# A fused transformer block on eight cores: expert tiles placed part by part, less beside VectorE's search, probabilities in the first half of a step

## What was changed

An expert tile is no longer one slot that all engines walk alike. Its parts (up, linear, product, tanh, weigh, down) are placed one by one in the order of each engine, with three or four buffers where there were two. VectorE keeps, for chunks 0 to 2, the maximum of the logits and the top two; the rest of norm and routing goes to ScalarE, GpSimd and TensorE (the residual is added by matmuls with the identity), and so do the gate rows, most of the first layer norm's scaling and the sums of the outputs. The expert biases come from a bfloat16 matmul of three parts, so that ScalarE evacuates a hidden tile with one copy of 384 columns. The router weights are split into three bfloat16 parts. In steps 6 to 15 the remaining three tiles of the step before are taken in the first two quarters of a step. WORK gets three buffers and LEFT two. Filler matmuls around the norm and routing of chunks 0 to 2 go.

```diff
+LINEAR = 4
+HIDDEN = 3
+PARTS = 3
...
-SLOTS = FT + 3
-SLOTS_IN = {7: (0, 0, 0, 2), 8: (1, 1, 1, 1), 9: (1, 0, 0, 0), 10: (1, 1, 2, 1), 11: (1, 1, 1, 3), 12: (1, 2, 2, 1), 13: (1, 4, 0, 1), 14: (1, 0, 1, 4), 15: (2, 2, 0, 1)}
-SLOTS_LATE = (2, 1, 1, 0, 1, 0, 2)
...
-KEEP_BUSY = {('c', 0): 6, ('x', 0): 1, ('h', 0): 3, ('k', 0): 2, ('hidden', 2): 5, ('norm', 2): 8, ('hidden', 1): 4, ('hidden', 0): 4, ('hidden', 3): 3, ('out', 3): 2, ('norm', 3): 3, ('route', 0): 5, ('rows', 0): 3, ('route', 1): 3, ('rows', 1): 3, ('t', 0): 3, ('t1', 0): 2, ('t2', 0): 2, ('s3', 0): 1, ('s5', 0): 1, ('s9', 0): 2, ('s10', 0): 2, ('s11', 0): 2, ('scores', 13): 1, ('scores', 14): 1, ('scores', 15): 1, ('scores', 16): 1, ('scores', 17): 1, ('scores', 18): 1, ('scores', 19): 1, ('scores', 20): 1, ('scores', 21): 1, ('scores', 22): 1, ('scores', 23): 1, ('scores', 24): 1, ('scores', 25): 1, ('scores', 26): 1, ('scores', 27): 1}
+KEEP_BUSY = {('c', 0): 6, ('x', 0): 1, ('h', 0): 3, ('k', 0): 2, ('out', 3): 2, ('norm', 3): 3, ('hidden', 3): 3, ('t', 0): 3, ('t1', 0): 2, ('t2', 0): 2, ('s3', 0): 1, ('s5', 0): 1, ('s9', 0): 2, ('s10', 0): 2, ('s11', 0): 2, ('scores', 13): 1, ('scores', 14): 1, ('scores', 15): 1, ('scores', 16): 1, ('scores', 17): 1, ('scores', 18): 1, ('scores', 19): 1, ('scores', 20): 1, ('scores', 21): 1, ('scores', 22): 1, ('scores', 23): 1, ('scores', 24): 1, ('scores', 25): 1, ('scores', 26): 1, ('scores', 27): 1}
...
-CHUNK_WORK = {(5, 2): (('project', 0),), (6, 0): (('root', 0),), (6, 3): (('norm', 0),), (7, 0): (('router', 0),), (9, 1): (('project', 1),), (9, 3): (('root', 1),), (10, 1): (('norm', 1),), (10, 3): (('router', 1),), (13, 1): (('project', 2),), (13, 2): (('root', 2),), (14, 0): (('norm', 2),), (14, 1): (('router', 2),), (15, 1): (('gather', 12), ('gather', 13)), (15, 3): (('gather', 14),)}
...
-BESIDE = {1: ((4, 'inputs', 0),), 6: ((22, 'norm', 0),), 7: ((4, 'scale', 0), (19, 'logits', 0), (30, 'route', 0)), 9: ((29, 'norm', 1),), 10: ((8, 'scale', 1),), 11: ((0, 'logits', 1), (17, 'route', 1)), 12: ((9, 'finish', 0),), 14: ((0, 'norm', 2), (9, 'scale', 2), (13, 'logits', 2), (16, 'route', 2), (29, 'finish', 1))}
...
+PLACED = {
+    "PE": {
+        (3, 1): "bias", (5, 8): "project0", (5, 20): "norm0", (7, 0): "rows0", (7, 12): "up", (7, 17): "up", (7, 19): "up",
...
+        (14, 4): "up down up up up", (14, 5): "down down", (14, 15): "up down up down up up gather13 down", (15, 2): "down",
+        (15, 4): "down up up down up up down up", (15, 5): "down", (15, 15): "up down gather14 down down down",
+        (16, 1): "down down",
+    },
...
+    "ACT": {
+        (2, 20): "bias", (5, 8): "project0 lift0", (5, 9): "square0", (5, 20): "norm0", (6, 0): "router0", (7, 0): "rows0",
...
+        (14, 10): "tanh tanh linear linear", (14, 12): "linear finish1 linear tanh tanh tanh",
+        (14, 16): "linear linear tanh tanh tanh linear linear linear", (15, 10): "tanh tanh tanh linear",
+        (15, 12): "linear linear tanh", (15, 16): "tanh", (15, 21): "tanh",
...
+    "POOL": {
+        (1, 18): "zero1 zero2", (2, 18): "bias zero3", (3, 18): "gates", (4, 18): "attention",
+        (5, 21): "spread2 sel lift0 experts0 root0 experts1", (6, 13): "router0 spread3 pick0", (7, 13): "product",
...
+        (15, 11): "product product product weigh weigh weigh product product product weigh weigh weigh product product product weigh",
+        (16, 8): "weigh weigh product product product weigh weigh weigh",
...
+BESIDE = {6: ((18, 'logits', 0), (31, 'route', 0)), 9: ((9, 'logits', 1), (17, 'route', 1)), 12: ((31, 'logits', 2),), 13: ((5, 'route', 2),)}
...
+PROBS_EARLY = (6, 7, 8, 9, 10, 11, 12, 13, 14, 15)
...
 def probs_at(st, k):
+    if st in PROBS_EARLY:
+        return [(st - 1, x) for x in ((1, 2), (3,), (), ())[k]] + ([(st, 0)] if k == TILES - 1 else [])
+    return probs_evenly(st, k)
...
+def shares(H):
+    yield "probs", H
+    yield "left", H
+    if H % TILES:
+        yield "weighed", H - 1
...
+def ordered(engine, st):
+    placed = PLACED[engine]
+    at = 0
+    for piece in pieces(st):
+        yield from named(placed.get((st, at), ""))
+        yield piece
+        at += 1
+    yield from named(placed.get((st, at), ""))
...
-        WORK = sb("WORK", [P, TURNS, TILES, N])
+        WORK = sb("WORK", [P, DEEP, TILES, N])
         SHIFT = sb("SHIFT", [P, DEEP, TILES, N])
-        LEFT = sb("LEFT", [P, DEEP, TILES, N], BF16)
+        LEFT = sb("LEFT", [P, TURNS, TILES, N], BF16)
...
+            SPLIT = 4
+            def split_scores(c):
+                pool.tensor_copy(rparts[:, 0, :], score[:, :]).then_inc(s["split"], 1)
+                pool.wait_ge(s["split"], SPLIT * c + 1)
+                pool.tensor_tensor(rlow[:, :], score[:, :], rparts[:, 0, :], ALU.subtract).then_inc(s["split"], 1)
+                pool.wait_ge(s["split"], SPLIT * c + 2)
+                pool.tensor_copy(rparts[:, 1, :], rlow[:, :]).then_inc(s["split"], 1)
+                pool.wait_ge(s["split"], SPLIT * c + 3)
+                pool.tensor_tensor(rparts[:, 2, :], rlow[:, :], rparts[:, 1, :], ALU.subtract).then_inc(s["split"], 1)
...
+            def minus_mean(c):
+                pool.wait_ge(s["lifted"], c + 1)
+                pool.tensor_scalar(nmean2[:, :], sum2[:, :], -1.0 / D, 1.0, ALU.mult, ALU.mult).then_inc(s["ln2"], 1)
+            def scale_2(c):
+                pool.wait_ge(s["squared"], c + 1)
+                pool.tensor_scalar(var2[:, :], ssq2[:, :], 1.0 / D, EPS, ALU.mult, ALU.add).then_inc(s["ln2"], 1)
+                pool.wait_ge(s["ln2"], 3 * c + 2)
+                pool.tensor_tensor(rstd2[:, :], var2[:, :], minus_half[:, 0:1], ALU.pow).then_inc(s["ln2"], 1)
+                pool.wait_ge(s["ln2"], 3 * c + 3)
+                pool.tensor_scalar(xn2[:, :], x2[:, c, :], nmean2[:, :], rstd2[:, :], ALU.add, ALU.mult).then_inc(s["xn2_done"], 1)
+            PICKS = 6
+            def biased_scores(c):
+                pool.wait_ge(s["rexp_done"], c + 1)
+                pool.tensor_tensor(rinv[:, :], rtotal[:, :], minus_one[:, 0:1], ALU.pow).then_inc(s["pick"], 1)
+                pool.wait_ge(s["pick"], PICKS * c + 1)
+                pool.tensor_scalar(score[:, :], rexp[:, :], rinv[:, :], 1.0, ALU.mult, ALU.mult).then_inc(s["pick"], 1)
+                pool.wait_ge(s["pick"], PICKS * c + 2)
+                pool.tensor_tensor(rbias[:, :], score[:, :], col("gb"), ALU.add).then_inc(s["route"], 1)
+                split_scores(c)
+            def pick(c):
+                pool.wait_ge(s["top"], 2 * c + 2)
+                pool.tensor_copy(ridf[:, :], ridx[:, 0:2]).then_inc(s["pick"], 1)
+                pool.wait_ge(s["pick"], PICKS * c + 3)
+                pool.tensor_scalar(rhit[:, 0, :], col("iota"), ridf[:, 0:1], 1.0, ALU.is_equal, ALU.mult).then_inc(s["pick"], 1)
+                pool.tensor_scalar(rhit[:, 1, :], col("iota"), ridf[:, 1:2], 1.0, ALU.is_equal, ALU.mult).then_inc(s["pick"], 1)
+                pool.wait_ge(s["pick"], PICKS * c + 5)
+                pool.tensor_tensor(rhit[:, 0, :], rhit[:, 0, :], rhit[:, 1, :], ALU.add).then_inc(s["pick"], 1)
+                pool.wait_ge(s["pick"], PICKS * c + 6)
+                after(pool, s["rwT_full"], c)
+                pool.wait_ge(s["ones"], 5)
+                pool.wait_ge(s["padded"], 3)
+                pool.wait_ge(s["split"], SPLIT * (c + 1))
+                pool.tensor_tensor(routed(rw), rparts[:, :, :], rhit[:, 0, :].unsqueeze(1).to_broadcast([P, PARTS, E]), ALU.mult)\
+                    .then_inc(s["rw_done"], 1)
             def product(T, w):
                 pool.wait_ge(s["a_done"], T + 1)
-                pool.wait_ge(s["c_done"], T + 1)
-                after(pool, s["h_done"], T - 1)
-                pool.tensor_tensor(fu[:, T % 2, 0:w], fa[:, T % 2, 0:w], fc[:, T % 2, 0:w], ALU.mult)\
+                after(pool, s["h_done"], T - HIDDEN + 1)
+                pool.tensor_tensor(fu[:, T % HIDDEN, 0:w], fe[:, T % LINEAR, 0:w], fe[:, T % LINEAR, P:P + w], ALU.mult)\
                     .then_inc(s["u_done"], 1)
             def weigh(T, w):
                 pool.wait_ge(s["t_done"], T + 1)
-                pool.tensor_scalar(ft[:, T % 2, 0:w], ft[:, T % 2, 0:w], 1.0, 1.0, ALU.add, ALU.mult)\
+                pool.tensor_scalar(ft[:, T % HIDDEN, 0:w], ft[:, T % HIDDEN, 0:w], 1.0, 1.0, ALU.add, ALU.mult)\
                     .then_inc(s["t1_done"], 1)
-                pool.wait_ge(s["r_done"], T + 1)
-                pool.tensor_tensor(fu[:, T % 2, 0:w], fu[:, T % 2, 0:w], fr[:, T % 2, 0:w], ALU.mult)\
+                pool.tensor_tensor(fu[:, T % HIDDEN, 0:w], fu[:, T % HIDDEN, 0:w], fe[:, T % LINEAR, 2 * P:2 * P + w], ALU.mult)\
                     .then_inc(s["v_done"], 1)
                 pool.wait_ge(s["v_done"], T + 1)
                 pool.wait_ge(s["t1_done"], T + 1)
-                after(pool, s["w2_done"], T - 1)
-                pool.tensor_tensor(fh[:, T % 2, 0:w], fu[:, T % 2, 0:w], ft[:, T % 2, 0:w], ALU.mult)\
```

(192 more changed lines are left out.)

328 lines of the change are left out of this document (169 added, 159 removed), and 5 rows, old and new, of the table PLACED.

## What the kernel has to compute

```python
mod = (silu(c) @ wmod).reshape(8, 6, 1, 128)          # sa, ca, ga, sb, cb, gb
ga = sign(ga) * max(|ga|, 0.25); gb = sign(gb) * max(|gb|, 0.25)
h = layernorm(x) * (1 + ca) + sa
# attention: 16 heads of 8, causal, the 32 largest scores of each row are kept
scores = where(causal, -inf, q @ k.T / sqrt(8))
attn = softmax(only_top_32(scores)); x = x + ga * ((attn @ v) @ Wo.T + bo)
h = layernorm(x) * (1 + cb) + sb
# experts: 8 routed (2 per token) and one shared, hidden size 176
s = softmax(h @ gate_w.T); idx = top_2(s + gate_b); rw = s at idx, else 0
y = sum_e rw[e] * (silu((h @ w1[e] + b1[e]) * (h @ w3[e] + b3[e])) @ w2[e] + b2[e])
z = the same expert form with the shared weights
out = x + gb * (y + z)
```

## The kernel as it stood

| | before |
|---|---|
| measured time, median of 3 | 241.86 us (241.46 to 242.08) |
| time of the profiled execution | 241.52 us |
| its span on the slowest core | 239.7 us (all cores 237.2 to 239.7) |
| VectorE busy | 213.6 us (89%) |
| TensorE matmul busy | 206.1 us (86%) |
| ScalarE busy | 157.1 us (66%) |
| GpSimd busy | 121.8 us (51%) |

### One profiled run, no edit

One profiled execution on the slowest core, in us unless ns is written; L12 is line 12 of the kernel. 1 busy time (PEld: TensorE's weight loads), 2 busy tenths in 40 slices (PEclk: granted clock), 3 DMA queues, 4 the chain that ended last, 5 costly groups with the idle time before them and its releaser, 6 DMA issues. The chain is left out here.

```text
span 239.7 us, 5368 instructions; the slowest of 8 cores (237.2 to 239.7 us)
## 1 busy us (share of the span) xinstructions
PE 206.1 (86%) x1546; PEld 179.2 (75%) x1546; DVE 213.6 (89%) x867; ACT 157.1 (66%) x515; POOL 121.8 (51%) x249
## 2 busy tenths in 40 slices
PE   6997999899299999989786988979776897697996
PEld 6986887687288888778575876877676897596895
DVE  3599799999999999999999999999999999902684
ACT  2446887758146996696775869966626577665471
POOL 4822999942303576342953375882502468638100
PEclk9999999999769999999999999999979799999999
DMA  5792000000000000000000000000000000000000
GB/s 103 171 270 114 1 1 4 0 0 5 0 0 3 1 0 4 0 0 3 1 0 3 3 14 0 1 0 3 1 0 3 11 1 4 0 0 4 0 11 14
DMA packets 3635, 4.53 MB, mean 19 GB/s; under 512 B 643, under 2 KB 3213, under 8 KB 3606
## 3 DMA queue, kind: packets, MB, share of 16 engines
q1 hardware_dynamic: 3174, 3.87, 5.8%
q10 hardware_dynamic: 432, 0.31, 0.8%
HBM read 3.92 MB, written 0.26 MB: 17 GB/s over the span
## 5 line engine op out<-in xcount | busy, mean ns | idle before, releaser
L553 DVE MATCH_REPLACE8 WORK<-TOPV,WORK 128x48 f32<-128x48 f32 (+29 forms) x180 | 76.4, 430 | 0.0
L546 DVE MAX8 TOPV<-WORK 128x8 f32<-128x48 f32 (+29 forms) x180 | 70.7, 434 | 0.0
L1052 PE MATMUL pO<-VX,PT 128*128 128x128 f32 x320 | 49.5, 287 | 0.5
L1010 PE MATMUL pS<-KT,QB 128*128 128x128 f32 (+24 forms) x116 | 41.5, 440 | 5.1 <-ACT S L781 3.8
L1052 PEld LDWEIGHTS pO<-VX,PT 128*128 128x128 f32 x320 | 41.3, 194 | 1.7 <-ACT PT L817 1.5
L453 POOL TENSOR_TENSOR rsum<-ORAW,minus_one 128x4 f32<-128x4 f32 x15 | 15.1, 1009 | 40.1 <-ACT ORAW L822 40.1
L473 POOL TENSOR_TENSOR fu<-fa,fc 128x128 f32<-128x128 f32 x39 | 17.8, 456 | 34.7 <-ACT fc L884 25.9
L817 ACT ACTIVATE PT<-pT 128x128 f32<-128x128 f32 (+3 forms) x64 | 28.0, 437 | 7.5 <-PE pT L1040 7.3
L781 ACT ACTIVATE S<-pS 128x80 f32<-128x80 f32 (+29 forms) x58 | 23.5, 405 | 13.8 <-PE pS L1011 13.7
L797 ACT ACTIVATE SHIFT<-S,NMAX 128x16 f32<-128x16 f32 (+31 forms) x64 | 29.5, 507 | 1.0
L1025 PE MATMUL pT<-w_ident,SHIFT 128*128 128x128 f32 x156 | 29.1, 289 | 0.0
(11 more groups left out here) (174 smaller groups left out, 431.8 us busy)
## 6 DMA issues: line engine op xcount, KB each, us to landing
w_w<-in_w SPq DMA_DIRECT2D x3, 832.0 KB
w_wmod_cols<-in_wmod_cols ACTq DMA_DIRECT2D x2, 128.0 KB, 4.2
xres<-in_x SPq DMA_DIRECT2D x4, 64.0 KB, 3.0
out<-osum SPq DMA_DIRECT2D x4, 64.0 KB, 1.6
xin<-in_x SPq DMA_DIRECT2D x1, 192.0 KB, 4.9
w_wmod_rows<-in_wmod_rows SPq DMA_DIRECT2D x1, 128.0 KB
xin<-in_x SPq DMA_DIRECT2D x1, 64.0 KB, 2.4
w_ident<-in_ident SPq DMA_DIRECT2D x1, 64.0 KB, 3.4
```

What stands on the lines that cost most here:

```text
L546: dve.max(TOPV[:, slot, k, 8 * r:8 * r + 8], source(st, k, r)).then_inc(s["search"], 1)
L553: dve.match_replace(out=WORK[:, st % TURNS, k, 0:n], in_to_replace=TOPV[:, slot, k, 8 * r:8 * r + 8], in_values=source(st, k, r), imm_valu ...
L1010: pe.matmul(bank[:, 0:wide], QB[:, j, :, :], KT[:, g, 0:wide], start=True, stop=False)
L1052: ins = pe.matmul(pO[:, VW * k:VW * k + VW], PT[:, H % 2, P * c:P * c + P], VX[:, c, k % NG, :], start=c == 0, stop=c == blocks - 1)
```

## On the chip

Change in run time: -5.3%.

The kernel now takes 228.94 us (median of 4 runs, 228.75 to 229.31) against 241.78 us on the same chip: ratio 0.947, 95% interval [0.945, 0.949], or 12.8 us less.

What follows compares the result with a forecast made beforehand. The prediction took VectorE's search to bound the kernel for most of its span. Its terms gave 241.9 - 9.5 (search) - 1.5 (behind it) + 0.5 (last router weights) = 231.4 us; it predicted 231.5 us, between 227.5 and 238.0.

Steps and rivals of the forecast that it cites:

- the saving behind the search: VectorE's 7.68 us wait for the last outputs: only two down products left there, saving 1.5 us.
- the last routing: Splitting the last router weights into three bfloat16 parts on GpSimd: a cost of about 0.5 us.
- the saving of the early instructions: Gate rows and other early inputs leaving VectorE: about 2.5 us saved.
- The term of the search: Search ends 9.5 us sooner: 6.0 from chunks 0 to 2, 2.5 early inputs, 1 third WORK buffer and earlier probabilities.
- The way to the other side: Steps 6 to 15: longer chains and slower TensorE idle VectorE by over 11 us, making 244 us; slower given 0.06.

## Looking back

### Why the prediction was right, and where its terms were off

The forecast was 231.5 us with a range of 227.5 to 238.0, and a faster kernel. It measured 228.94 us. The direction and the mechanism were right: VectorE's search is the limit, and what leaves VectorE comes back in time. Three of its terms missed, though: the saving behind the search was put too small, the last routing was given a cost that it does not have, and the saving of the early instructions is partly lost to new waits.

**The main cause of the gain is that VectorE has about 50 instructions fewer among its search.** With 49 of the same kinds put back on VectorE and nothing else altered, the kernel took 235.2 us instead of 228.9, which is 6.3 of the 12.8 us. With 27 of them left out of the kernel before (and what they compute left out with them), in its old order, it took 237.6 us instead of 241.8. Another 2.7 us came back when 12 matmuls were put back behind the search (below). These 9.0 us are shown by putting things back; the other 3.8 us are read from the traces alone. The profile agrees that VectorE sets the time: in the changed kernel VectorE is busy for 173.97 of the 174 us between 25 and 199 us.

On the slowest cores the stages add up to the whole: the search starts 0.8 us later (between the cores of the one execution before, its start varies by 2 us), is 8.5 us shorter, the wait behind it is 3.75 us shorter, and what follows is 1.4 us shorter, 12.8 us together.

**The term of the search came near: 9.5 us predicted, 8.5 us measured on the slowest cores and 9.4 us in the median of the eight.** From its first 64-wide MAX8 to its end the search took 197.3 us before, and 188.8 us (slowest core) or 187.9 us (median) after. The parts differ from the sum, though. The instructions were put at 8.5 us; put back they lengthened the search by 7.2 us and hid 1.5 us of waiting, 8.7 us in all, and up to 1.5 us of that is too much, because the ones put back last longer than the ones that left (13.3 against 11.8 us in sum). The saving of the early ones (gate rows, first norm) is partly lost: in the first 28 us VectorE now waits 1.9 us for ScalarE's copies of the scores, where it waited 0.6 us (core 3 of each). Against this, its wait of 1.4 us for a free buffer of WORK, the search's copy of the scores, is gone; I had put 1 us for this and the earlier probabilities. That wait has its own row in the kernel before, and none in the changed one:

```profile
28.75 0.09 DVE L553 MATCH_VALUE_LOAD WORK<-TOPV,S 128x8 f32 x1 [1.39 <-ACT LEFT L809]
```

The third buffer is the likely reason, and it was not tried alone. The wait stays at 1.4 us with two buffers in the kernel with 27 instructions less and in the one with the earlier probabilities, and it does not come back with three buffers and 49 instructions more. The small waits that VectorE had besides, 0.7 us in all from 25 to 209 us on core 3, are gone as well. 8.7 plus 1.4 plus 0.7 less 1.3 us is 9.5, against 9.4 measured; but by as much as the 8.7 is too high, up to 1.5 us, part of the gain has no name here.

**The term behind the search was mis-sized: 1.5 us predicted, 3.75 us measured.** VectorE's wait for the last outputs fell from 7.68 to 3.93 us. The prediction counted eight expert slots behind the search; there are seven, of which three, each of four matmuls, stood ahead of the last products in a TensorE queue without a gap. TensorE's timeline of the kernel before has them one behind the other (the first slot and the start of the second; "x2" is one f32 matmul, which the trace records as two instructions):

```profile
212.04 0.39 PE L1103 MATMUL F<-h2T,w_w 128*128 128x128 f32 x2
212.26 0.39 PE L1104 MATMUL F<-h2T,w_w 128*128 128x128 f32 x2
212.48 0.39 PE L1105 MATMUL F<-rwT,w_sel 128*128 128x128 f32 x2
212.71 0.39 PE L1113 MATMUL pY<-w_gb,fh 128*128 128x128 f32 x2
212.93 0.39 PE L1103 MATMUL F<-h2T,w_w 128*128 128x128 f32 x2
```

A matmul takes 0.22 us here (212.04 to 212.26), so 12 are 2.7 us, and this is what 12 put back into the changed kernel cost: 231.6 us against 228.9, with the wait at 6.6 us. They could have been counted before the result: I took the full window of TensorE as a hint, and did not price the matmuls. The other 1.1 us is nearly all TensorE's own lag. Before, at the end of the search (209.8 us) it was still in the products of a tile and had the four transposes of a tile's shifted scores to do, and began the next transposes of a mask 1.1 us behind it; after, it has waited 1.67 us for that mask and begins 0.1 us behind the end of the search (202.1 us). First the kernel before, then the changed one:

```profile
210.87 0.39 PE L1040 MATMUL pT<-far_ident,LEFT 128*128 128x128 bf16 x4
```

```profile
202.18 0.40 PE L1206 MATMUL pT<-far_ident,LEFT 128*128 128x128 bf16 x4 [1.67 <-ACT LEFT L961]
```

**What let the slots go is likely that chunk 2 was ready sooner; no run shows it.** The rows below are the router weights of chunk 2: on VectorE in the kernel before, on GpSimd in the changed one.

```profile
184.83 0.22 DVE L641 SCALAR_TENSOR_TENSOR rw<-rexp,rinv,rhit 128x8 f32<-128x8 f32 x1
```

```profile
151.07 0.23 POOL L661 TENSOR_TENSOR rw<-rparts,rhit 128x24 bf16<-128x24 bf16 x1
```

They come 25 us before the end of the search in the one and 51 us in the other. A slot keeps GpSimd for 1.84 us, so the 13 tiles of a chunk need 24 us of it, beside the outputs of each step. In the old order the two other places that were tried for four of the late slots did not help: ahead of the end of the search they made the kernel 247.2 us against 241.4, with GpSimd full and the wait for the last outputs at 13.3 us on the slowest core; behind the last projection they made it 247.9 us against 241.8, because the last norm's inverse root then stood behind them on GpSimd. So the slots could not simply be moved in the old order. Whether the earlier routing or the single placing of the parts makes the room was not tried apart.

**The last routing was given a cost of 0.5 us that it does not have; the stretch from the last outputs to the end became 1.4 us shorter** (22.2 us before, 20.8 us after). The four GpSimd steps that split the last router weights run beside VectorE's search for the top two, and end at 214.26 us, while VectorE multiplies by them at 214.50:

```profile
213.78 0.19 POOL L549 CAST rparts<-rlow 128x8 bf16<-128x8 f32 x1
214.06 0.20 POOL L551 TENSOR_TENSOR rparts<-rlow,rparts 128x8 bf16<-128x8 f32 x1
```

```profile
214.50 0.18 DVE L829 TENSOR_TENSOR rw<-rparts,rhit 128x24 bf16<-128x24 bf16 x1
```

They cost nothing. The fused negation gives 0.2 us, and chunk 2's output sum, 0.2 us, is off VectorE; a wait of 0.4 us for TensorE near the end is gone, and another is 0.2 us shorter. The last 0.4 us was not taken apart.

**Of the earlier probabilities no gain can be shown.** They take the remaining tiles of the step before in the first half of a step. Put alone into the kernel before they made it 1.5 us slower (242.9 us against 241.4). In the changed kernel they may be what lets the parts be placed, but no run shows it.

**The way to the other side did not come.** It was that VectorE would starve, because the chains through ScalarE and GpSimd are longer and TensorE's clock falls without its filler. TensorE's clock did fall: after 188 to 191 us, in which it was busy for 1.21 of 3.00 us, it was granted 0.50 (its lower level, 1.2 GHz) from 192 to 197 us (0.52 in the mean from 191 to 192), and 1.00 (2.4 GHz) again from 198, after being busy without a gap from 194.71. GpSimd is 18.5 us busier. But VectorE was busy for all of this time (6.00 of 6.00 us from 195 to 201): neither reached it.

The Trainium skill, in "Perfetto Trace Analysis", section "Optimizing Scalar/DVE Operations", says that with VectorE saturated it may make sense to give work to ScalarE or even GpSimd. By that, the runs agree: 49 instructions back on VectorE cost 6.3 us. The same section warns that GpSimd and VectorE share a read port of SBUF. For the search itself the profile shows no such loss: in the kernel before, with GpSimd idle, one 464-wide MATCH_REPLACE8 of a pair starts 0.62 us behind the other, and in the changed kernel, with GpSimd at its hidden tiles (busy from 167.50 to 169.98 us), 0.60 us:

```profile
175.04 0.62 DVE L553 MATCH_REPLACE8 WORK<-TOPV,WORK 128x464 f32<-128x464 f32 x1
...
175.66 0.62 DVE L553 MATCH_REPLACE8 WORK<-TOPV,WORK 128x464 f32<-128x464 f32 x1
```

```profile
169.28 0.65 DVE L754 MATCH_REPLACE8 WORK<-TOPV,WORK 128x464 f32<-128x464 f32 x1
...
169.88 0.65 DVE L754 MATCH_REPLACE8 WORK<-TOPV,WORK 128x464 f32<-128x464 f32 x1
```

### What to carry to other kernels

When one engine is busy from end to end, sum the start-to-start cost of everything on it that is not its main work; moved to engines with room it came back nearly one for one here, except where VectorE got new waits near the start. Behind the end of that engine's work, price what stands in the other engines' queues ahead of the last results, matmul by matmul: here it was paid in full. Such work can be moved only if its inputs are ready early enough and the helper that it needs longest has room for it, and a short instruction on the end's path must not stand behind it in that helper's queue.

### What the runs showed that was not expected

A change of place alone, of four slots of 1.84 us each on GpSimd, made the kernel before 5.8 to 6.2 us slower in either direction.

VectorE's small instructions are not all of one price beside a busy GpSimd, though the search's are. Of the six 128x128 f32 adds of two SBUF operands that were put back (0.28 to 0.67 us), one took 0.50 us while GpSimd was in a product of two SBUF tiles, and one 0.28 us in a gap of GpSimd (its timeline has nothing from 188.25 to 188.66 us):

```profile
138.37 0.50 DVE L869 TENSOR_TENSOR idle<-xin 128x128 f32<-128x128 f32 x1
```

```profile
138.26 0.46 POOL L682 TENSOR_TENSOR fh<-fu,ft 128x128 f32<-128x128 f32 x1
```

```profile
188.41 0.28 DVE L869 TENSOR_TENSOR idle<-xin 128x128 f32<-128x128 f32 x1
```

The Trainium skill, in "SBUF — State Buffer", section "Who interferes with whom", says that a VectorE instruction with two SBUF inputs contends with a GpSimd instruction that reads SBUF, and one with at most one SBUF input, outside the two-port modes, does not. By that rule the adds wait and the search does not, and the trace agrees with both (0.50 against 0.28 us, 0.60 against 0.62 us). (MATCH_REPLACE8 reads one tile; an instruction of its own loads its eight values.) The adds that the change took away read PSUM and SBUF and took 0.27 us in the mean, the six put back 0.44 us, which is 1.0 us of the 1.5 us by which those put back last longer.

Most of the rest is one instruction with a single tile as its input. A scaling that was put back took 0.92 us, where six others of its form took 0.26 us in the mean. It ended at 15.93 us, 0.09 us behind a GpSimd product (15.84 us). Whether it ran in a two-port mode the trace does not show:

```profile
15.01 0.92 DVE L877 TENSOR_SCALAR idle<-xin 128x128 f32<-128x128 f32 x1
```

```profile
14.78 1.06 POOL L434 TENSOR_TENSOR QB<-QT,w_cols 128x512 f32<-128x512 f32 x1
```
